# Waits by tile and by head in a four-layer graph kernel

**Profile.** One profiled execution on the slowest core, in us unless ns is written; L12 is line 12 of the kernel. 1 busy time (PEld: TensorE's weight loads), 2 busy tenths in 40 slices (PEclk: granted clock), 3 DMA queues, 4 the chain that ended last, 5 costly groups with the idle time before them and its releaser, 6 DMA issues.

```text
span 1280.4 us, 26311 instructions
## 1 busy us (share of the span) xinstructions
PE 1238.0 (97%) x8288; PEld 1022.5 (80%) x8288; DVE 982.8 (77%) x3896; ACT 1017.0 (79%) x2785; POOL 919.4 (72%) x1870
## 2 busy tenths in 40 slices
PE   7899999999999999999999999999999999999986
PEld 6677888887888888888888888888888887787775
DVE  3577778787787778878778887877888877787774
ACT  3698788888888888878888888888888888878842
POOL 5577677877778778777777877777777678676641
PEclk9999999999999999999999999999999999999999
DMA  7001111101111110111111011110001120000010
GB/s 209 1 26 35 34 42 43 34 18 34 43 43 42 42 34 18 34 42 43 43 42 33 11 43 42 43 43 26 15 28 43 34 67 23 20 26 18 18 33 26
DMA packets 43579, 47.84 MB, mean 37 GB/s; under 512 B 11184, under 2 KB 38960, under 8 KB 43440
## 3 DMA queue, kind: packets, MB, share of 16 engines
q1 hardware_dynamic: 43440, 46.15, 12.7%
HBM read 37.62 MB, written 8.52 MB: 36 GB/s over the span
## 4 chain that ended last, share of the span: by engine, by line
PE 71%; DVE 10%; ACT 9%; POOL 8%; issue 2%; DVEq 0%; POOLq 0%; ACTq 0%
PE ps L556 11%; PE ps L568 10%; PE ps L618 8%; PE ps L660 7%; PE ps L575 7%; PE ps L672 6%; PE ps L681 5%; PE ps L631 4%; PE ps L596 3%; PE ps L647 3%; DVE z L844 3%; ACT z L774 3%; PE ps L610 2%; POOL z L485 2%; POOL val L507 2%; ACT z L708 2%
## 5 line engine op out<-in xcount | busy, mean ns | idle before, releaser
L485 POOL TENSOR_SCALAR z<-z,rec 128x256 f32<-128x256 f32 x768 | 362.2, 495 | 139.9 <-DVE rec L921 125.0
L774 ACT ACTIVATE z<-z,neg_max 128x256 f32<-128x256 f32 x512 | 253.3, 500 | 31.1 <-DVE neg_max L910 30.8
L556 PE MATMUL ps<-ident,z 128*128 128x128 f32 x1792 | 237.5, 274 | 7.0 <-POOL z L530 3.3
L556 PEld LDWEIGHTS ps<-ident,z 128*128 128x128 f32 x1792 | 204.3, 141 | 32.4 <-issue 7.1
L910 DVE CUSTOM_DVE_ANT_0 z<-ps,mask_n 128x256 f32<-128x256 f32 x512 | 185.2, 417 | 41.9 <-PE ps L631 37.5
L708 ACT ACTIVATE z<-z,cols 128x256 f32<-128x256 f32 x320 | 137.5, 498 | 23.4 <-DVE neg_max L851 23.2
L844 DVE CUSTOM_DVE_ANT_0 z<-pT,mask_t 128x256 f32<-128x256 f32 x256 | 147.7, 635 | 2.2 <-DMA pT<-passing 2.2
L762 ACT ACTIVATE pT<-ps 128x1024 f32<-128x1024 f32 x128 | 129.6, 1017 | 23.4 <-PE ps L647 12.1
L530 POOL TENSOR_SCALAR z<-z,neg_max 128x256 f32<-128x256 f32 x128 | 64.2, 512 | 90.3 <-ACT z L708 90.2
L575 PE MATMUL ps<-val,pT 128*128 128x259 f32 x512 | 124.6, 388 | 3.2 <-ACT pT L791 2.9
L768 ACT ACTIVATE z<-z,neg_max 128x256 f32<-128x256 f32 x256 | 126.3, 498 | 0.3
(11 more groups left out here) (87 smaller groups left out, 2599.8 us busy)
## 6 DMA issues: line engine op xcount, KB each, us to landing
pT<-passing SPq DMA_DIRECT2D x32, 512.0 KB, 4.6
x_in<-in_x SPq DMA_DIRECT2D x32, 256.0 KB, 5.2
qkT<-in_adj SPq DMA_DIRECT2D x32, 256.0 KB, 2.8
out<-x_run SPq DMA_DIRECT2D x32, 256.0 KB, 4.2
w_sb<-in_L_gnn_W SPq DMA_DIRECT2D x3, 256.0 KB, 6.2
w_sb<-in_L_gnn_W SPq DMA_DIRECT2D x1, 512.0 KB, 7.9
passing<-cols SPq DMA_DIRECT2D x32, 4.0 KB, 2.0
pT<-in_L_gnn_a SPq DMA_DIRECT2D x2, 128.0 KB, 5.6
```

Of the source, the lines that this page charges most:

```text
L485: made = op.tensor_scalar(z[s][:, h % 4, t, :], z[s][:, h % 4, t, :], factor(h, t), 0.0, ALU.mult, ALU.add)
L556: done = tr(halves(b)[:, m, t * P:(t + 1) * P], z[s][:, h % 4, t, m * P:(m + 1) * P], ident[:])
L774: made = fn(z[s][:, h % 4, t, :], z[s][:, h % 4, t, :], ACT.Exp, scale=-1.0, bias=neg_max1[s][:, h, t:t + 1], accum_out=sum1[s][:, h, t:t ...
```

**Timings so far.**

| quantity | before |
|---|---|
| median of 3 runs | 1282.66 us (1282.36 to 1285.34) |
| profiled execution, its own time | 1282.11 us |
| its span, first to last instruction | 1280.4 us |
| TensorE (PE) busy | 1238.0 us, 97% |
| ScalarE (ACT) busy | 1017.0 us, 79% |
| VectorE (DVE) busy | 982.8 us, 77% |
| GpSimd (POOL) busy | 919.4 us, 72% |
| chain that ended last | PE 71%, DVE 10%, ACT 9%, POOL 8%, issue 2% |
| mean granted TensorE clock | 0.997 of full speed |

**Reference program.**

```python
h = relu(layernorm(x)); x = x + gat_one_head(h, W, a, adj)                 # softmax over axis 1, then leaky
h = relu(layernorm(x)); x = x + relu(attention_8_heads(h, Wq, Wk, Wv, adj)) @ Wo
h = relu(layernorm(x)); x = x + gat_1_head(elu(gat_4_heads(h, W1, adj)), W2, adj)   # softmax over axis 1
h = relu(layernorm(x)); x = x + attn(h, adj)    # e_ij = leaky(s_src[i] + s_dst[j] + b), softmax over j, times h
```

**Change tried.** Stages listed in `PARTS` add two or three steps instead of one: one for each tile or head, and in the score stages a last one for `neg_max`. Takers wait for `part(name, g, k)`. So the transposes `hT` wait for each normalised tile, with their loops turned to go tile by tile; the leaky step of the one-head stages waits for each score tile; `sb2b` and `sb3b` wait for each leaky tile; the transposes `tz2b` and `tz3b` for each of those; in layer 2 the transposes, their copies to SBUF and the matmuls after them go by head, so the copy `ev2` becomes two copies; the residual updates `ad3` and `ad4` take each tile of the closing sum, with a reciprocal of their own; `c4` takes each tile of `nm3`. Three entries of `SPARE_TURNS` change. The order of the stages and the arithmetic stay.

```diff
         SPARE_TURNS = {
-            ("hT0", 0): 50, ("hT0", 1): 4, ("ou0", 1): 15, ("hT1", 0): 9, ("tz0", 0): 9, ("tz1", 0): 3,
-            ("tz2b", 29): 4, ("ou3", 29): 3, ("pj3", 30): 15, ("tz2_0", 31): 6, ("tz3b", 30): 5, ("rw4", 31): 28,
-            ("tz3b", 31): 9,
+            ("hT0", 0): 50, ("pj0", 0): 11, ("hT0", 1): 4, ("ou0", 1): 15, ("hT1", 0): 9, ("tz0", 0): 9, ("tz1", 0): 3,
+            ("tz2b", 29): 4, ("ou3", 29): 3, ("pj3", 30): 15, ("tz2_0", 31): 6, ("tz3b", 30): 5, ("rw4", 31): 33,
...
+        PARTS = {"nm0": 2, "nm1": 2, "nm2": 2, "nm3": 2, "z0": 3, "z3": 3, "z4": 3, "z2_0": 3, "z2_1": 3,
+                 "lk3": 2, "lk4": 2, "sb2b": 2, "sb3b": 2, "sc2_0": 2, "sc2_1": 2, "tz2_0": 2, "tz2_1": 2,
+                 "ev2_0": 2, "ev2_1": 2, "ou3": 2, "ou4": 2}
+        def part(name, g, k):
+            return at[name, g] - PARTS[name] + 1 + k
...
-                    count[g % len(SLOTS)] += 1
+                    count[g % len(SLOTS)] += PARTS.get(name, 1)
...
                 elif name in ("sb2b", "sb3b"):
-                    pool.wait_ge(act_steps[s], at["lk3" if name == "sb2b" else "lk4", g])
...
+                    pool.wait_ge(dve_steps[s], at["z3" if name == "sb2b" else "z4", g])
+                    for t in range(T):
+                        pool.wait_ge(act_steps[s], part("lk3" if name == "sb2b" else "lk4", g, t))
+                        op.tensor_scalar(z[s][:, 0, t, :], z[s][:, 0, t, :], neg_max[s][:, t, 0:1], 1.0, ALU.add,
+                                         ALU.mult).then_inc(pool_steps[s], 1)
...
-            def transpose_p(s, h, b):
-                for m in range(T):
-                    for t in range(T):
+            def transpose_p(s, h, b, tiles=range(T)):
+                for t in tiles:
+                    for m in range(T):
...
             def weighted(s, b, rows, width):
                 for d in range(T):
+                    if d:
+                        done.then_inc(pe_steps[s], 1)
...
-                    pe.wait_ge(pool_steps[s], at[f"nm{name[-1]}", g])
-                    for c in range(C):
-                        for t in range(T):
+                    normal = f"nm{name[-1]}"
+                    for t in range(T):
+                        pe.wait_ge(pool_steps[s], part(normal, g, t))
+                        for c in range(C):
...
-                    pe.wait_ge(steps_of[f"ev2_{pair}"][s], at[f"ev2_{pair}", g])
                     for i in range(2):
                         h = 2 * pair + i
+                        pe.wait_ge(steps_of[f"ev2_{pair}"][s], part(f"ev2_{pair}", g, i))
...
-                    pe.wait_ge(pool_steps[s], at["sb2b" if name == "tz2b" else "sb3b", g])
-                    done = transpose_p(s, 0, b)
+                    for t in range(T):
+                        pe.wait_ge(pool_steps[s], part("sb2b" if name == "tz2b" else "sb3b", g, t))
+                        done = transpose_p(s, 0, b, (t,))
...
+                elif name in ("lk0", "lk3", "lk4"):
+                    for t in range(T):
+                        act.wait_ge(dve_steps[s], part("z" + name[-1], g, t))
...
                         if t and name != "lk0":
+                            made.then_inc(act_steps[s], 1)
+                        made = leaky_tile(s, t, cols3[s][:, t, 1:2] if name == "lk4" else val[s][:, t, D + 1:D + 2])
...
-                    made = v.tensor_copy(rows(pT[s], 2 * int(name[-1]), 2), both(f"tz2_{name[-1]}", g))
+                    for i in range(2):
+                        if i:
+                            made.then_inc(dve_steps[s], 1)
+                        dve.wait_ge(pe_steps[s], part(f"tz2_{name[-1]}", g, i))
+                        made = v.tensor_copy(rows(pT[s], 2 * int(name[-1]) + i, 1)[:, 0, :],
+                                             both(f"tz2_{name[-1]}", g)[:, i, :])
...
-                    n = inner_step(s, v.reciprocal(rec3[s][:], both(summed, g)[:, :, D + 2]))
-                    dve.wait_ge(dve_inner[s], n)
-                    for t in range(T):
+                    for t in range(T):
+                        dve.wait_ge(pe_steps[s], part(summed, g, t))
+                        n = inner_step(s, v.reciprocal(rec3[s][:, t:t + 1], both(summed, g)[:, t, D + 2:D + 3]))
+                        dve.wait_ge(dve_inner[s], n)
                         made = v.scalar_tensor_tensor(x_run[s][:, t, :], both(summed, g)[:, t, 0:D], rec3[s][:, t:t + 1],
                                                       x_run[s][:, t, :], ALU.mult, ALU.add)
                 elif name == "c4":
-                    dve.wait_ge(act_steps[s], at["nm3", g])
                     dve.wait_ge(rows_in, 16 * 5)
                     for t in range(T):
+                        dve.wait_ge(act_steps[s], part("nm3", g, t))
```

More of the change, by code:

```diff
@@ L486, in normalise @@
                                                 ALU.mult, ALU.add)
-                made.then_inc(pool_steps[s], 1)
+                    made.then_inc(pool_steps[s], 1)
             for name, g in turns("POOL"):
@@ L506, in _ @@
                     for t in range(T):
-                        made = op.tensor_scalar(hn[s][:, t, 0:D], (x_run[s] if layer else x_in[s])[:, t, :],
-                                                rstd[s][:, t:t + 1], shift[s][:, t:t + 1], ALU.mult, ALU.add)
-                    made.then_inc(pool_steps[s], 1)
+                        op.tensor_scalar(hn[s][:, t, 0:D], (x_run[s] if layer else x_in[s])[:, t, :],
+                                         rstd[s][:, t:t + 1], shift[s][:, t:t + 1], ALU.mult,
+                                         ALU.add).then_inc(pool_steps[s], 1)
                 elif name == "dt":
@@ L527, in _ @@
                 elif name in ("sb2b", "sb3b"):
-                    pool.wait_ge(act_steps[s], at["lk3" if name == "sb2b" else "lk4", g])
+                    pool.wait_ge(dve_steps[s], at["z3" if name == "sb2b" else "z4", g])
                     for t in range(T):
-                        made = op.tensor_scalar(z[s][:, 0, t, :], z[s][:, 0, t, :], neg_max[s][:, t, 0:1], 1.0,
-                                                ALU.add, ALU.mult)
-                    made.then_inc(pool_steps[s], 1)
+                        pool.wait_ge(act_steps[s], part("lk3" if name == "sb2b" else "lk4", g, t))
+                        op.tensor_scalar(z[s][:, 0, t, :], z[s][:, 0, t, :], neg_max[s][:, t, 0:1], 1.0, ALU.add,
+                                         ALU.mult).then_inc(pool_steps[s], 1)
                 elif name in ("sc2_0", "sc2_1"):
@@ L662, in _ @@
                 elif name in ("tz2_0", "tz2_1"):
-                    pe.wait_ge(pool_steps[s], at[f"sc2_{name[-1]}", g])
                     for i in range(2):
+                        if i:
+                            done.then_inc(pe_steps[s], 1)
+                        pe.wait_ge(pool_steps[s], part(f"sc2_{name[-1]}", g, i))
                         done = transpose_p(s, 2 * int(name[-1]) + i, b + i)
@@ L710, in leaky, with leaky_tile @@
                 return made
+            def leaky_tile(s, t, term):
+                return fn(z[s][:, 0, t, :], z[s][:, 0, t, :], ACT.Prelu, bias=term, scale=-1.0, alpha=SLOPE)
             act.wait_ge(ident_made, 4)
@@ L721, in _ @@
                     for t in range(T):
+                        if t:
+                            made.then_inc(act_steps[s], 1)
                         made = fn(hn[s][:, t, 0:D], x_run[s][:, t, :], ACT.Relu, scale=rstd[s][:, t:t + 1],
@@ L729, in _ @@
                     made = fn(val[s][:, :, 0:D + 2], both("pj0" if name == "pjE0" else "pj3", g)[:, :, 0:D + 2], ACT.Copy)
[L730 to L735, removed]
+                elif name in ("lk0", "lk3", "lk4"):
+                    for t in range(T):
+                        act.wait_ge(dve_steps[s], part("z" + name[-1], g, t))
+                        if t and name != "lk0":
+                            made.then_inc(act_steps[s], 1)
+                        made = leaky_tile(s, t, cols3[s][:, t, 1:2] if name == "lk4" else val[s][:, t, D + 1:D + 2])
                 elif name in ("lk2_0", "lk2_1"):
-                    first = 2 * int(name[-1])
-                    act.wait_ge(dve_steps[s], at[f"z2_{name[-1]}", g])
-                    made = leaky(s, (first, first + 1), lambda t, h: cols[s][:, t, 1, h:h + 1])
+                    for i in range(2):
+                        h = 2 * int(name[-1]) + i
+                        act.wait_ge(dve_steps[s], part(f"z2_{name[-1]}", g, i))
+                        made = leaky(s, (h,), lambda t, h: cols[s][:, t, 1, h:h + 1])
                 elif name == "ex0":
+                    act.wait_ge(dve_steps[s], at["z0", g])
                     act.wait_ge(act_steps[s], at["lk0", g])
@@ L764, in _ @@
                     first = 2 * int(name[-1])
+                    act.wait_ge(dve_steps[s], at[f"z2_{name[-1]}", g])
                     act.wait_ge(act_steps[s], at[f"lk2_{name[-1]}", g])
@@ L778, in _ @@
```

(28 more changed lines are left out.)

**Outcome.** Change in run time: -1.1%.

| quantity | after |
|---|---|
| median of 4 runs | 1268.57 us (1267.80 to 1268.71) |
| median of the kernel before, with a fourth run | 1282.51 us (1280.85 to 1285.34) |
| ratio to before, 95% interval | 0.9892 (0.9880 to 0.9904) |
| profiled execution, its own time | 1267.80 us |
| its span | 1265.9 us |

A forecast was written before the change was run, and what follows sets the result against it. TensorE was taken to bound the kernel, busy 1030.8 of 1040 us in the middle. About 1 us there, 5 us in the tail and 2.5 us in the first 80 us made 8.5 us less: 1274.2 us, range 1268 to 1280.

The forecast's parts named there:

- the middle was put at 1 us: 80 to 1120 us: of at most 9.2 us idle on TensorE, only about 1 us recovered, as work keeps order and size.
- The tail was forecast at 5 us: Last stretch: 3.5 us from row stages, closing sums, nm3 and c4, plus 1.5 us from layer 2's pairs.
- For the last graph's layers 3 and 4 the forecast had 3.5 us: Last graph's chain: row stages, closing sums, and nm3 with c4 overlap their neighbours, saving 3.5 us.
- Layer 3's row stage: Tail: leaky step and neg_max step start on tile 0, two transposes go ahead: about 1.2 us saved.
- the way from its closing sum to layer 4's scores: Tail: closing sum overlaps half the residual update, 0.4 us, and nm3 overlaps c4, 0.5 us.
- the last update: End of the chain: the closing sum overlaps half of the residual update, 0.4 us saved.
- The last layer's row stage: Tail: same stage as layer 3's; with nine idle turns (0.98 us) before the transposes taken out, 1.0 us saved.
- The rest of the tail: Near the end: layer 2's two-head pairs save about half a copy and half a transpose group, 1.5 us.
- The first 80 us: Start of the kernel: same stages with an almost empty pipeline, about 2.5 us saved.
- The eleven new idle turns: First 80 us: eleven added idle turns fall into a wait; no size given.
- VectorE's cost: 128 half copies for 64 whole ones cost some 0.2 us more each pair, off the path in the middle.
- The danger named, the low clock: Last sums run more at lower clock while VectorE delays buffers: 1283 us; chances 0.16 within 0.3%, 0.06 slower.

The follow-up runs named there:

- the second profile of the changed kernel: The changed kernel as it is, measured again beside the run with the row stages alone: 1267.92 us, ratio 0.9892 to the kernel before.

**Why the prediction was right in direction and too small in size.**

The forecast was 1274.2 us, from 8.5 us saved. The kernel went from 1282.5 to 1268.6 us, 13.9 us.

**Main cause of the outcome.** TensorE bounds this kernel. Between 80 and 1120 us it stood idle for 9.2 us, of which 6.0 us were waits for GpSimd's last piece of a stage that came after TensorE's turn. Most was gained in front of the transposes of layer 4's row stage (3.2 us). With the score, leaky and neg_max steps handed over by tile, GpSimd's last tile comes before that turn. The same matmuls come 6.8 us earlier over 80 to 1120 us. With the row stages alone handed over by tile, and all other waits for whole stages, 4.8 us is gained there. With them alone handed over whole again, 4.25 us is lost, and the time is 1275.7 us, 0.9960 of before against 0.9892 for the whole change. Not all of this lies at the row stages' own hand-overs. By tile and alone they also gave 1.4 us at the transposes of layer 2's input, where the whole change gave 1.8 us, although the normalised rows were still handed over whole: GpSimd ended them sooner, at one graph's turn 0.48 us before TensorE was ready for them, where TensorE had waited 0.78 us. Some 5 us more come from the tail, where no single part carries the gain, and 2.2 us from the first 80 us.

**The step that failed: the middle was put at 1 us.** The forecast took 9.2 us of idle time as the bound there, and then only 1 us because TensorE's work and order stay. That does not follow: order and work set its busy time, not its waits. The list of waits of that same stretch had the answer. In the kernel before, 2.7 us of it were waits for the normalised rows and 1.9 us waits for the step with neg_max: 4.6 us in ten waits, all at hand-overs that the change splits. After the change the first fell to 1.0 us and the second was gone.

**The bound itself was loose.** Idle time fell by 4.5 us (9.2 to 4.7) while 6.8 us were gained. Four back-to-back transposes are recorded as 0.60 us and one as 0.27 us, so they start 0.11 us apart, and the first 0.16 us of a wait look busy. At one turn of the transposes of layer 4's row stage 0.46 us of idle time went, and the lead grew by 0.63 us. With 0.16 us added to each, the ten waits come to 6.2 us. That is an estimate in hindsight, and only near the 6.8 us: 1.0 us of these waits stayed, and smaller gains came elsewhere.

The Trainium skill (Perfetto Trace Analysis, section Optimizing Scalar/DVE Operations) says that where ScalarE and VectorE are not saturated but cause bubbles elsewhere, breaking up instructions may let work finish sooner. The trace agrees with the first half: VectorE was at 77% and rose by 13.2 us of busy time, while the kernel became 13.9 us shorter. No run here shows the second half by itself, since the gain in the middle came from finer signals between instructions that stayed as they were, and the copies and reciprocals, which were broken up, stayed so in every experiment.

**The tail was forecast at 5 us and gained 5.0 us, in part by luck.** The 5.0 us run to the start of the last matmul; to the end of the span it is 5.4 us. In the second profile of the changed kernel, in which the low clock missed graph 30's projection with W2 (`pj3`), these are 6.2 and 6.6 us. For the last graph's layers 3 and 4 the forecast had 3.5 us. From the eviction of the last graph's own `pj3` to the end of the span it was 26.4 us before (1253.97 to 1280.4) and 23.0 us after (1242.95 to 1265.9), 3.4 us less, but by other terms. Layer 3's row stage gave 0.5 us for a forecast of 1.2 us, the way from its closing sum to layer 4's scores 0.5 us for 0.9 us, and the last update 0.4 us as forecast. The last layer's row stage gave 2.1 us for 1.0 us: besides the nine idle turns, the closing sum of graph 30, the graph before it, stood in front of its transposes, and that sum took 1.91 us for 3.47 us as the clock stayed up. The rest of the tail had 1.5 us in the forecast and gained 2.0 us (3.2 us in the second profile), and not as a sum of separate terms. The row stages alone lost 0.9 us in the tail, where graph 30's `pj3` ran in part at half clock and took 1.7 us longer than before. With layer 2's pairs, the closing sums and layer 4's score terms (`c4`) whole again, the tail lost 5.2 us, 2.9 us of it by the half clock: the last three pieces of TensorE's work then took 2.43, 0.87 and 3.80 us, against 1.75, 0.45 and 2.00 us at full clock.

**The first 80 us were forecast at 2.5 us and gained 2.2 us, over half of it for another reason.** The eleven new idle turns were said merely to fall into a wait. They do, and that kept the clock up: the first projection took 3.31 us before, 2.00 us after, and 3.68 us with the old turns in the changed kernel. This is 1.3 us of the 2.2.

**VectorE's cost was about right.** Half a copy took 682 ns against 1219 ns for a whole one, so two halves cost 0.145 us more where 0.2 us was forecast, and a single wait of TensorE in the middle, 0.4 us, is put down to these copies. The Trainium skill (the same section) gives about 125 ns of access overhead, as engine-busy time, for each VectorE instruction on PSUM; the extra busy time of one more such copy here, 145 ns, is close to it.

**The danger named, the low clock, was real but passed.** It left the first projection and graph 30's closing sum and, in one profile of the changed kernel, came to graph 30's projection with W2 (5.23 us for 3.73 us).

**What to carry to other kernels.**

- Where one engine is nearly full, list its waits by stretch, and ask of each whether the change splits that hand-over. Here the sum over the waits came nearer than a share of the idle time (6.2 us against 1 us, for 6.8 us gained), and idle time recorded between overlapping matmuls is less than what a wait costs.
- In this deep pipeline with fixed order, a hand-over by tile paid where the last tile of the stage before arrived after the busy engine's turn, and also where it let the late engine end its next stage sooner. The other splits gave little in the middle (1.2 to 1.6 us for layer 2's pairs, the closing sums and `c4` together). At the ends, where the pipeline runs dry, the effects did not add up, and the clock accounts for part of that.
- Idle turns that keep the clock have to be set anew when waits move: with the old ones the first projection took 3.68 us for 2.00 us.

**What the hardware showed that was not expected.**

The same wait can end with the clock high or low. Two profiled executions of the changed kernel have the same 2.60 us wait in front of graph 30's `pj3`, the projection with W2. The timeline shows 5.23 us for its sixteen matmuls in one:

```profile
1224.62 5.23 PE L695 MATMUL ps<-w_sb,pT 128*128 128x258 f32 x16 [2.60 <-DVE pT L975]
```

and 3.73 us in the other:

```profile
1225.30 3.73 PE L695 MATMUL ps<-w_sb,pT 128*128 128x258 f32 x16 [2.60 <-DVE pT L975]
```

In the first the granted clock was at half level for 3.4 us from 1224.3 us, and in the second it stayed at full level there. A difference of 1.5 us in one tail is therefore no proof of a cause. The four timings of the second measurement fit this, though no trace of the other three shows where: two executions with a mean granted clock of 1.000 took 1265.97 and 1266.84 us, and two with 0.999 and 0.998 took 1269.42 and 1269.00 us.
